# Reordering the period boundary of a 16-batch pipeline: the Q transform before w's transposes, and the banks of the transposed y exchanged

## The chip, the cores and the metric

The kernel runs on one core of a Trainium2 chip. The metric is the device time in microseconds (us) of the whole program, the median of several executions. The engines are named as the profile names them: PE (TensorE, with PEld for its weight loads), DVE (VectorE), ACT (ScalarE), POOL (GpSimd) and SP (SyncE, which issues the DMAs).

## The reference

The program is two layers of a transformer with gated cross attention, on x of 16 batches x 128 positions x 1024 channels. Only the first layer is touched by the change:

```
x = x + tanh(g_xattn[0]) * autocorrelation(layernorm(x), ctx, ctx)   # 8 heads; FFT over the 128 positions
x = x + tanh(g_ffn[0])   * routed_lora_ffn(layernorm(x))             # 1024x1024 weight, 8 experts of rank 16
x = x + tanh(g_xattn[1]) * attention(ctx, layernorm(x), ctx)         # second half of the program
x = x + tanh(g_ffn[1])   * clamped_lora_ffn(layernorm(x))            # second half of the program

autocorrelation: corr = ifft(fft(q) * conj(fft(k))); the 9 largest of each channel -> softmax weights w
                 out  = sum over the 9 of w_i * v shifted by idx_i (as a product of spectra)
routed_lora_ffn: base = y W^T + b;  p = softmax(y R^T + rb) (15 logits), its 8 largest kept
                 h = y A^T (8 experts x 16), weighted by the experts' p;  out = base + 2 (h B)
```

## The kernel before, in words

The program has two functions. `correlation_and_routed_ffn` does the first layer for all 16 batches and leaves x2 in device memory; `attention_and_clamped_ffn` does the second. Only the first is changed. Each of its batches is one tile of 128 positions x 1024 channels. Fourier transforms are matmuls with constant matrices. Most products are made in three matmuls of split operands (`exact3`, L83 to L85): hi is the value rounded to fp32r, lo the remainder. The split needs ACT (copy to hi) and then DVE or POOL (subtract to get lo).

The work is a software pipeline over periods. In period b four batches are in flight: the loads and V spectra of b+2, the correlation of b+1, the weights' spectrum and inverse transform of b, and the FFN of b-1. Each engine has an order of its own, written out by hand in a function `period(b, s)`, and waits on semaphores. There is no planner. Periods -2 to 1 and 14 to 16 are written out; 2 to 13 are a loop of two periods a turn.

Names that matter here. PE: `weights_back` (L831) transposes w, two halves of four transposes, into ps_b; `q_cyc` is the Q transform, six matmuls of 512 columns into ps_a; `a_and_router` is 24 matmuls of 144 columns into ps_h (router logits and h); `w_spectrum` makes w's spectrum; `transpose_h` (L881) transposes the weighted h; `transpose_y` (L856) transposes the normalised x1, called y, at the end of the period, first half into bank ps_t and second half into bank ps_h. ACT: `yt_out` (L478) copies the transposed y to its hi part, `wt_out` (L403) the same for w, `scale_w` (L485) scales w in eight instructions, four for each half, and `x_sum` (L413), `c_high` (L472), `x_squares` (L417) prepare batch b+2. DVE: `yt_low` (L662), `wt_low` (L568), `products` (L578, L580), `parts` (L636 to L639), `logits` (L668), and a chain of small router steps, of which each waits for the one before: L682, L686, L690, L694, L699, and `weigh_h` (L706), which writes h_w. POOL: `c_low` (L363), `x_rstd`, `x1_bias` (L319), `z_half` (L327, L329), `q_low` (L323), in this order.

PE cannot start `transpose_h` before DVE has written h_w, and all PE work behind it waits too, since PE runs its list in order.

Of the kernel before, what the change touches and what calls it, by code (L numbers as in the profile page):

```python
# [12 lines left out]
P = 128  # L13
KT = D // P
# [66 lines left out]
def exact3(nc, out, stat, mov, start, stop):  # L81

    nc.tensor.matmul(out, stat[1], mov[0], start=start, stop=False)  # L83
    nc.tensor.matmul(out, stat[0], mov[1], start=False, stop=False)  # L84
    return nc.tensor.matmul(out, stat[0], mov[0], start=False, stop=stop)  # L85


def correlation_and_routed_ffn(nc, x, ctx_in, g_x, g_f, w_t, bias, ar_t, rb, b_t, emap, consts, x2_dram):
# [8 lines left out]
    with ctx:  # L97
        def sb(name, shape, dt=FP):
            return ctx.enter_context(nc.sbuf_tensor(name, shape, dt))

        def pb(name, cols):
            return ctx.enter_context(nc.psum_tensor(name, [P, cols], FP))

        def sem(name):
            return ctx.enter_context(nc.semaphore(name))
# [15 lines left out]
        y = zr  # L121
        x1, x2 = sb("x1", [P, D]), sb("x2", [P, D])
        yh, yl = sb("ln_x1_t_hi", [P, KT, P], FR), sb("ln_x1_t_lo", [P, KT, P], FR)
# [31 lines left out]
        ps_h = pb("ps_h", HALF)  # L155
        ps_a, ps_b = pb("ps_a", D), pb("ps_b", D)
        ps_t = pb("ps_t", HALF)
# [17 lines left out]
        yt_mm, yt_hi, yt_lo, ar_mm = sem("yt_mm"), sem("yt_hi"), sem("yt_lo"), sem("ar_mm")  # L175
# [21 lines left out]
        def has(b):  # L197

            return not isinstance(b, int) or 0 <= b < B

        def at(b, n):

            return isinstance(b, int) and b == n

        def over(b, n):

            return not isinstance(b, int) or b >= n

        def cols(h):
            return slice(h * HALF, (h + 1) * HALF)  # L210

        def blocks(h):
            return range(h * KT // 2, (h + 1) * KT // 2)

        def span(h):
            return slice(h * KT // 2, (h + 1) * KT // 2)

        def blk(g):
            return slice(g * P, (g + 1) * P)
# [173 lines left out]
        def _(act):  # L393
# [5 lines left out]
            def wt_out(b, h):  # L399
                act.wait_ge(wt_mm, 2 * b + h + 1)  # L400
                if over(b, 1):
                    act.wait_ge(w_mm, 2 * b)
                nc.scalar.activation(wth[:, cols(h)], ps_b[:, cols(h)], ACT.Copy).then_inc(wt_hi, 1)  # L403
# [7 lines left out]
            def x_sum(b):  # L411
                act.wait_ge(xq_in, 16 * (b + 1))
                nc.scalar.activation(xq[:, :], xq[:, :], ACT.Copy, accum_out=xsum[:, 0:1]).then_inc(sum_r, 1)  # L413
# [60 lines left out]
            def yt_out(b, h):  # L474
                act.wait_ge(yt_mm, 2 * b + h + 1)
                if over(b, 1):
                    act.wait_ge(main_mm, b)
                nc.scalar.activation(yh[:, span(h), :], (ps_t, ps_h)[h][:, :].rearrange("p (k t) -> p k t", t=P),  # L478
                                     ACT.Copy).then_inc(yt_hi, 1)

            def scale_w(b, h):
                act.wait_ge(ms_r, b + 1)
                act.wait_ge(diff_r, 2 * b + h + 1)
                for g in blocks(h):
                    ins = nc.scalar.activation(c1[:, blk(g)], c1[:, blk(g)], ACT.Copy, scale=ms[:, g:g + 1])  # L485
                ins.then_inc(w_r, 1)

            def period(b, s):
                if at(b, -2):
                    act.wait_ge(consts_in, 32)  # L490
                    nc.scalar.activation(fh[:, :, :], kc[:, 0:N_SPLIT * P].rearrange("p (n f) -> p n f", f=P),
                                         ACT.Copy).then_inc(f_hi, 1)
                if has(b - 1):
                    yt_out(b - 1, 0)
                    yt_out(b - 1, 1)
                if has(b):
                    wt_out(b, 0)
                    wt_out(b, 1)
                if has(b + 2):
                    x_sum(b + 2)  # L500
                    c_high(b + 2)
                    x_squares(b + 2)
                if at(b, -2):
                    act.wait_ge(gates_in, 32)
                    nc.scalar.activation(tg[:, :], gates[:, :], ACT.Tanh).then_inc(tanh_done, 1)
                if has(b + 2):
                    x_ln(b + 2)
                if has(b - 1):
                    router_exp(b - 1)
                if has(b + 2):  # L510
                    q_high(b + 2)
                if has(b + 1):
                    corr_exp(b + 1, 0)
                    corr_exp(b + 1, 1)
                if has(b - 1):
                    ht_out(b - 1)
                if has(b + 2):
                    vr_out(b + 2, s)
                if at(b, -1):
                    split_weights((SPLITS_AT[0], SPLITS_AT[1]))  # L520
                if has(b + 2):
                    vi_out(b + 2, s)
                if at(b, -2):
                    split_weights((0, SPLITS_AT[0]))
                if has(b):
                    x1_ln(b)
                if has(b + 1):
                    scale_w(b + 1, 0)
                    scale_w(b + 1, 1)
                if at(b, -1):  # L530
                    split_weights((SPLITS_AT[1], len(SPLITS)))
# [4 lines left out]
        def _(dve):  # L536
# [122 lines left out]

            def yt_low(b, h):  # L660
                dve.wait_ge(yt_hi, 2 * b + h + 1)
                nc.vector.tensor_tensor(yl[:, span(h), :], (ps_t, ps_h)[h][:, :].rearrange("p (k t) -> p k t", t=P),  # L662
                                        yh[:, span(h), :].bitcast(FP), ALU.subtract).then_inc(yt_lo, 1)

            def logits(b):
# [121 lines left out]
        def _(pe):  # L787
# [19 lines left out]
            def q_cyc(b):  # L807
                pe.wait_ge(q_lo, b + 1)
                if over(b, 2):
                    pe.wait_ge(x1_r, 2 * (b - 1))  # L810
                for h in range(2):
                    ins = transform(ps_a[:, cols(h)], Q_CYC, qh, ql, cols(h))
                ins.then_inc(q_mm, 1)
# [36 lines left out]
            def transpose_y(b):  # L850
                for h in range(2):
                    pe.wait_ge(y_r, 2 * b + h + 1)
                    if over(b, 1) and h == 0:
                        pe.wait_ge(ht_lo, b)
                    for k in range(4):
                        ins = nc.tensor.transpose((ps_t, ps_h)[h][:, blk(k)], y[:, blk(4 * h + k)],  # L856
                                                  cst[:, IDENT - N_SPLIT, :])
                    ins.then_inc(yt_mm, 1)

            def a_and_router(b):  # L860
                pe.wait_ge(yt_lo, 2 * (b + 1))
                if not over(b, 1):
                    pe.wait_ge(stage_lo, len(SPLITS))
                for k in range(KT):
                    ins = exact3(nc, ps_h[:, 0:AR], (yh[:, k, :], yl[:, k, :]), (arh[:, k, :], arl[:, k, :]),
                                 k == 0, k == KT - 1)
                ins.then_inc(ar_mm, 1)
# [22 lines left out]
            def period(b, s):  # L890
                if at(b, -2):
                    pe.wait_ge(consts_in, 32)
                    pe.wait_ge(f_lo, 1)
                if has(b):
                    weights_back(b)
                if has(b + 1):
                    q_cyc(b + 1)
                if has(b - 1):
                    a_and_router(b - 1)
                if has(b):  # L900
                    w_spectrum(b, 0)
                if has(b + 1):
                    correlate(b + 1)
                if has(b - 1):
                    ffn_main(b - 1, range(0, 1))
                if has(b):
                    w_spectrum(b, 1)
                if has(b - 1):
                    ffn_main(b - 1, range(1, 3))
                    transpose_h(b - 1)  # L910
                if has(b):
                    inverse(b, 0)
                if has(b - 1):
                    ffn_main(b - 1, range(3, 4))
                if has(b + 2):
                    v_re(b + 2)
                if has(b):
                    inverse(b, 1)
                if has(b - 1):
                    ffn_main(b - 1, range(4, 5))  # L920
                if has(b + 2):
                    v_im(b + 2)
                if has(b - 1):
                    ffn_main(b - 1, range(5, 8))
                    lora(b - 1)
                if has(b):
                    transpose_y(b)

            periods(pe, period)


# [753 lines left out]
```

## Time and profile before

| | |
|---|---|
| median of 3 runs | 1366.94 us (1366.92 to 1368.96) |
| the profiled execution | 1368.35 us, of which its span 1366.5 us |
| first layer | from 0 to about 573 us of the span |
| PE, DVE, ACT, POOL busy | 92%, 73%, 53%, 44% of the span |
| one period of the loop | 31.9 us (y's transposes start at 208.99 and 240.89 us) |
| PE clock granted, mean | 0.97 |

A row of the timeline gives the start of an instruction (or of a run of equal ones, "x4"), its duration, engine, line, operation and tiles; in brackets stands how long the engine had been idle and what ended that. PE instructions overlap in their rows, so the time that one costs is the distance of two starts, called a slot below. Tiles have the names of the trace: ln_x_t is the transposed y, corr_a_less is c1 (w before its transpose), z_re is also y.

### The profile page before, as it was taken

Reading aid. Unit: us, or ns where it says so; the run is one execution under the profiler, and the core shown is the slowest. Engines: PE = TensorE matmul, PEld = TensorE weight load, DVE = VectorE, ACT = ScalarE, POOL = GpSimd, SP = SyncE. Lnnn points to the kernel's source line nnn. Section 1 sums busy time; section 2 is a strip of 40 time slices with the busy share of each in tenths; the row PEclk is TensorE's granted clock in tenths of the full one; section 3 lists DMA queues with packets and bytes.
Section 4 is the critical chain, followed back from the end, with each engine's and each line's share of the span. In section 5 each row is a group of like instructions: output and inputs, shape, how many; then the busy total and the mean of one; then the engine's idle time right before and its main releaser. Section 6 shows DMA issues by size and latency. Waiting matters only on the chain.

```text
span 1366.5 us, 23345 instructions
## 1 busy us (share of the span) xinstructions
PE 1258.2 (92%) x7360; PEld 1085.6 (79%) x7360; DVE 999.2 (73%) x2243; ACT 727.6 (53%) x1449; POOL 598.9 (44%) x583
## 2 busy tenths in 40 slices
PE   3589999999999999657999999999999999999976
PEld 2467777777777776546899989999999999999975
DVE  3788888888888886267776677667866776677642
ACT  5755555555555532056656555655555555555521
POOL 2555555555555543144453345334533453345310
PEclk9799999999999999888999999999999999999997
DMA  6322232333222220132111011101111111111000
GB/s 236 109 70 86 88 97 87 100 108 107 91 85 85 85 54 31 64 139 93 47 47 47 31 61 46 46 31 61 48 44 33 59 56 36 39 54 62 1 16 31
DMA packets 42683, 92.64 MB, mean 68 GB/s; under 512 B 4752, under 2 KB 22288, under 8 KB 42640
## 3 DMA queue, kind: packets, MB, share of 16 engines
q1 hardware_dynamic: 42640, 92.11, 21.0%
q8 instruction: 22, 0.36, 0.1%
q14 instruction: 21, 0.17, 0.0%
HBM read 62.67 MB, written 16.78 MB: 58 GB/s over the span
## 4 chain that ended last, share of the span: by engine, by line
PE 40%; DVE 10%; issue 4%; ACT 2%; POOL 0%; DVEq 0%; DMA 0%; POOLq 0%; ACTq 0%
PE ps_t L1544 6%; PE ps_f L83 6%; PE ps_f L85 6%; PE ps_f L84 6%; PE ps_o L83 3%; PE ps_o L85 3%; PE ps_o L84 3%; DVE neg_row_max L1365 3%; PE ps_s L83 3%; PE ps_s L84 3%; PE ps_s L85 2%; DVE probs_t_lo L1379 2%; DVE bn L1331 1%; DVE x L1387 1%; DVE y_t_lo L1392 1%
## 5 line engine op out<-in xcount | busy, mean ns | idle before, releaser
L1138 POOL TENSOR_SCALAR probs<-probs,row_inv,tanh_gates 128x1024 f32<-128x1024 f32 x128 | 153.7, 1201 | 228.8 <-DVE row_inv L1372 223.9
L1226 ACT ACTIVATE probs_t_hi<-ps_t 128x512 fp32r<-128x512 f32 x256 | 138.8, 595 | 119.0 <-PE ps_t L1544 118.9
L1365 DVE TENSOR_REDUCE neg_row_max<-ps_s 128x1 f32<-128x1024 f32 x128 | 155.5, 1215 | 61.3 <-PE ps_s L85 61.1
L1217 ACT ACTIVATE probs<-ps_s,neg_row_max 128x1024 f32<-128x1024 f32 x128 | 143.4, 1120 | 58.3 <-DVE neg_row_max L1365 58.3
L1379 DVE TENSOR_TENSOR probs_t_lo<-ps_t,probs_t_hi 128x512 fp32r<-128x512 f32 x256 | 163.8, 681 | 9.7 <-ACT probs_t_hi L1226 9.5
L83 PE MATMUL ps_o<-probs_t_hi,v_t_lo 128*128 128x256 f32 x512 | 152.8, 298 | 3.7 <-DVE x L1387 3.7
L1544 PE MATMUL ps_t<-ident,probs 128*128 128x128 f32 x1024 | 138.7, 277 | 15.0 <-DVE probs_t_lo L1379 8.3
L1544 PEld LDWEIGHTS ps_t<-ident,probs 128*128 128x128 f32 x1024 | 117.3, 141 | 43.9 <-POOL probs L1138 16.6
L85 PE MATMUL ps_o<-probs_t_hi,v_t_hi 128*128 128x256 f32 x512 | 145.6, 284 | 0.0
L84 PE MATMUL ps_o<-probs_t_lo,v_t_hi 128*128 128x256 f32 x512 | 145.5, 284 | 0.0
L83 PE MATMUL ps_f<-a_w_hi,y_t_lo 128*128 128x384 f32 x384 | 134.7, 351 | 3.8 <-ACT ps_f L1260 1.7
L84 PE MATMUL ps_f<-a_w_lo,y_t_hi 128*128 128x384 f32 x384 | 130.6, 340 | 0.0
L85 PE MATMUL ps_f<-a_w_hi,y_t_hi 128*128 128x384 f32 x384 | 130.5, 340 | 0.0
L83 PE MATMUL ps_s<-q_hi,c_lo 128*128 128x512 f32 x256 | 103.5, 404 | 16.9 <-POOL q_lo L1122 15.9
L83 PE MATMUL ps_ffn<-w_hi,ln_x_t_lo 128*128 128x512 f32 x256 | 114.2, 446 | 0.0
L83 PEld LDWEIGHTS ps_o<-probs_t_hi,v_t_lo 128*128 128x128 f32 x512 | 98.2, 192 | 6.0 <-issue 4.8
L84 PE MATMUL ps_s<-q_lo,c_hi 128*128 128x512 f32 x256 | 101.8, 398 | 0.0
L85 PE MATMUL ps_s<-q_hi,c_hi 128*128 128x512 f32 x256 | 101.0, 394 | 0.0
L85 PE MATMUL ps_ffn<-w_hi,ln_x_t_hi 128*128 128x512 f32 x256 | 100.7, 394 | 0.0
L84 PE MATMUL ps_ffn<-w_lo,ln_x_t_hi 128*128 128x512 f32 x256 | 99.9, 390 | 0.0
L84 PEld LDWEIGHTS ps_o<-probs_t_lo,v_t_hi 128*128 128x128 f32 x512 | 98.6, 193 | 0.0
L85 PEld LDWEIGHTS ps_o<-probs_t_hi,v_t_hi 128*128 128x128 f32 x512 | 98.5, 192 | 0.0
(208 smaller groups left out, 3230.4 us busy)
## 6 DMA issues: line engine op xcount, KB each, us to landing
x_ln<-in_x SPq DMA_DIRECT2D x16, 512.0 KB, 3.4
ctx<-in_ctx SPq DMA_DIRECT2D x16, 512.0 KB, 4.1
x_res<-in_x SPq DMA_DIRECT2D x16, 512.0 KB, 4.0
x_dram<-x SPq DMA_DIRECT2D x16, 512.0 KB, 2.9
x2in<-x_dram SPq DMA_DIRECT2D x16, 512.0 KB, 3.2
ctx_stage<-in_ctx SPq DMA_DIRECT2D x16, 512.0 KB, 4.1
ctx_stage<-in_ctx_t SPq DMA_DIRECT2D x16, 512.0 KB, 3.8
out<-z SPq DMA_DIRECT2D x16, 512.0 KB, 2.7
```

Of the source, the lines that this page charges most:

```text
L83: nc.tensor.matmul(out, stat[1], mov[0], start=start, stop=False)
L84: nc.tensor.matmul(out, stat[0], mov[1], start=False, stop=False)
L85: return nc.tensor.matmul(out, stat[0], mov[0], start=False, stop=stop)
L1138: nc.gpsimd.tensor_scalar(pr[n % 2][:, :], pr[n % 2][:, :], rinv[:, n:n + 1], tg[:, 0:1], ALU.mult, ALU.mult).then_inc(prob_r, 1)
L1217: nc.scalar.activation(pr[n % 2][:, :], ps_s[n % 2][:, :], ACT.Exp, bias=nmx[:, n:n + 1], accum_out=rsum[:, n:n + 1]).then_inc(exp_r, 1)
L1226: nc.scalar.activation(pth[g % 2][:, 4 * h:4 * h + 4, (n % GT) * P:(n % GT + 1) * P], ps_t[h][:, :].rearrange("p (k t) -> p k t", t=P), AC ...
L1331: ch.add(nc.vector.bn_stats(bn[:, h, :], src[:, cols(h)]))
L1365: nc.vector.tensor_reduce(nmx[:, n:n + 1], ps_s[n % 2][:, :], AX.X, ALU.max, negate=True).then_inc(max_r, 1)
L1379: nc.vector.tensor_tensor(ptl[g % 2][part], ps_t[h][:, :].rearrange("p (k t) -> p k t", t=P), pth[g % 2][part].bitcast(FP), ALU.subtract). ...
L1387: nc.vector.tensor_tensor(x3[s][:, part], ps_o[:, 0:GC], x2[s][:, part], ALU.add).then_inc(x3_r, 1)
L1392: nc.vector.tensor_tensor(yl[:, 4 * h:4 * h + 4, :], ps_t[h][:, :].rearrange("p (k t) -> p k t", t=P), yh[:, 4 * h:4 * h + 4, :].bitcast(F ...
L1544: ins = nc.tensor.transpose(ps_t[h][:, k * P:(k + 1) * P], src, ident[:, :])
```

## The change

PE starts a period with the Q transform of b+1 instead of the transposes of w. The transposed y's first half goes to ps_h and its second to ps_t, so the wait for `ht_lo` (the transposed h in ps_t has been read) moves to the second half. `a_and_router`, which writes to ps_h, waits for the lo part of y's first half alone, and for the second half's before its fifth of eight steps. ACT reads out y's first half at the end of the same period, between the two halves of `scale_w`, and only the second half at the start of the next. No instruction is added or removed.

```diff
 def yt_out(b, h):                                            # ACT
-    nc.scalar.activation(yh[:, span(h), :], (ps_t, ps_h)[h][:, :].rearrange("p (k t) -> p k t", t=P),
+    nc.scalar.activation(yh[:, span(h), :], (ps_h, ps_t)[h][:, :].rearrange("p (k t) -> p k t", t=P),
                          ACT.Copy).then_inc(yt_hi, 1)
...
                 if has(b - 1):                               # ACT, start of its period
-                    yt_out(b - 1, 0)
                     yt_out(b - 1, 1)
                 if has(b):
                     wt_out(b, 0)
...
                 if has(b + 1):                               # ACT, end of its period
                     scale_w(b + 1, 0)
+                if has(b):
+                    yt_out(b, 0)
+                if has(b + 1):
                     scale_w(b + 1, 1)
...
 def yt_low(b, h):                                            # DVE: (ps_t, ps_h)[h] -> (ps_h, ps_t)[h]
...
             def transpose_y(b):                              # PE
                 for h in range(2):
                     pe.wait_ge(y_r, 2 * b + h + 1)
-                    if over(b, 1) and h == 0:
+                    if over(b, 1) and h == 1:
                         pe.wait_ge(ht_lo, b)
                     for k in range(4):
-                        ins = nc.tensor.transpose((ps_t, ps_h)[h][:, blk(k)], y[:, blk(4 * h + k)],
+                        ins = nc.tensor.transpose((ps_h, ps_t)[h][:, blk(k)], y[:, blk(4 * h + k)],
...
             def a_and_router(b):                             # PE
-                pe.wait_ge(yt_lo, 2 * (b + 1))
+                pe.wait_ge(yt_lo, 2 * b + 1)
...
                 for k in range(KT):
+                    if k == KT // 2:
+                        pe.wait_ge(yt_lo, 2 * b + 2)
...
+                if has(b + 1):                               # PE, start of its period
+                    q_cyc(b + 1)
                 if has(b):
                     weights_back(b)
-                if has(b + 1):
-                    q_cyc(b + 1)
                 if has(b - 1):
                     a_and_router(b - 1)
```

## Rows read from the trace of the kernel before

**Rows 1.** Windows: stretch, length, busy time of each engine (instructions), granted clock, DMA share, GB/s.

```profile
145.00:500.00 355.00, 349.17 (x1846) 278.44 (x1844) 315.26 (x885) 200.18 (x405) 188.04 (x177) 1.00 0.30 91
```

**Rows 2.** Waits from 100 to 500 us: who waited for whom, total, times, longest.

```profile
PE ps_t L881 <- DVE h_w L706: 6.1, 12, 0.6
```

**Rows 3.** PE timeline around the transpose of h, a period of the loop.

```profile
225.18 0.39 PE L85 MATMUL ps_ffn<-w_hi,ln_x_t_hi 128*128 128x512 f32 x1
...
227.13 1.02 PE L847 MATMUL ps_a<-z_im,cst 128*128 128x512 f32 x2
```

**Rows 4.** PE timeline at the same place of period 14, which has no wait there.

```profile
512.30 0.39 PE L85 MATMUL ps_ffn<-w_hi,ln_x_t_hi 128*128 128x512 f32 x1
...
513.49 1.02 PE L847 MATMUL ps_a<-z_im,cst 128*128 128x512 f32 x2
```

**Rows 5.** DVE timeline, the router steps of the same loop period.

```profile
216.50 0.69 DVE L636 TENSOR_TENSOR z_re<-ps_b,v_re 128x512 f32<-128x512 f32 x1 [0.86 <-PE ps_b L85]
...
220.98 0.70 DVE L686 TENSOR_SCALAR p_kept<-logits_less,p_inv 128x15 f32<-128x15 f32 x1
221.71 1.22 DVE L690 TENSOR_TENSOR p_kept<-p_kept,p_exp 128x15 f32<-128x15 f32 x1
222.97 2.43 DVE L694 TENSOR_TENSOR p_onehot<-onehot,p_kept 128x120 f32<-128x120 f32 x1
...
225.75 0.29 DVE L706 TENSOR_TENSOR h_w<-ps_h,expert_w 128x128 f32<-128x128 f32 x1
```

**Rows 6.** POOL timeline of the same stretch.

```profile
218.03 2.36 POOL L319 TENSOR_TENSOR x<-x,gbias 128x1024 f32<-128x1024 f32 x1
220.36 1.29 POOL L327 TENSOR_TENSOR z_re<-z_re,k_cyc 128x512 f32<-128x512 f32 x1
221.61 1.29 POOL L329 TENSOR_TENSOR z_im<-z_im,k_cyc_swapped 128x512 f32<-128x512 f32 x1
222.86 2.39 POOL L323 TENSOR_TENSOR q_lo<-x_ln,q_hi 128x1024 fp32r<-128x1024 f32 x1
```

**Rows 7.** DVE timeline of period 14, where POOL has nothing under way.

```profile
508.57 0.28 DVE L694 TENSOR_TENSOR p_onehot<-onehot,p_kept 128x120 f32<-128x120 f32 x1
```

**Rows 8.** DVE and POOL timelines, a later stretch of the loop period.

```profile
229.31 0.86 DVE L594 MAX8 top_next<-exp_corr 128x8 f32<-128x128 f32 x4
...
229.34 1.30 POOL L329 TENSOR_TENSOR z_im<-z_im,k_cyc_swapped 128x512 f32<-128x512 f32 x1
```

**Rows 9.** PE timeline at the period boundary.

```profile
208.99 0.60 PE L856 MATMUL ps_t<-cst,z_re 128*128 128x128 f32 x4
...
209.86 1.11 PE L831 MATMUL ps_b<-cst,corr_a_less 128*128 128x128 f32 x8
210.73 0.48 PE L83 MATMUL ps_a<-q_hi,f_lo 128*128 128x512 f32 x1
...
212.22 0.23 PE L83 MATMUL ps_h<-ar_hi,ln_x_t_lo 128*128 128x144 f32 x1
```

**Rows 10.** ACT timeline at the period boundary.

```profile
207.62 2.65 ACT L485 ACTIVATE corr_a_less<-corr_a_less,top_sum 128x128 f32<-128x128 f32 x8 [0.38 <-POOL corr_a_less L367]
210.17 0.57 ACT L478 ACTIVATE ln_x_t_hi<-ps_t 128x512 fp32r<-128x512 f32 x1
...
212.08 1.06 ACT L413 ACTIVATE x_ln<-x_ln 128x1024 f32<-128x1024 f32 x1
```

**Rows 11.** PE timeline of the last two periods, 15 and 16.

```profile
527.97 0.33 PE L83 MATMUL ps_h<-ar_hi,ln_x_t_lo 128*128 128x144 f32 x1 [1.15 <-DVE ln_x_t_lo L662]
...
556.27 0.34 PE L83 MATMUL ps_h<-ar_hi,ln_x_t_lo 128*128 128x144 f32 x1 [1.70 <-DVE ln_x_t_lo L662]
```

**Rows 12.** Windows of PE: stretch, length, busy (instructions), granted clock, DMA; early period 0, then period 15.

```profile
56.00:57.00 1.00, 1.00 (x4) 0.50 0.95 381
...
532.00:533.00 1.00, 1.00 (x5) 0.50 0.00 0
```

**Rows 13.** PE timeline of period 0.

```profile
59.05 0.50 PE L83 MATMUL ps_b<-w_time_hi,f_lo 128*128 128x512 f32 x1 [1.19 <-DVE w_time_lo L568]
```

More of the change, by code:

```diff
@@ L661, in yt_low @@
                 dve.wait_ge(yt_hi, 2 * b + h + 1)
-                nc.vector.tensor_tensor(yl[:, span(h), :], (ps_t, ps_h)[h][:, :].rearrange("p (k t) -> p k t", t=P),
+                nc.vector.tensor_tensor(yl[:, span(h), :], (ps_h, ps_t)[h][:, :].rearrange("p (k t) -> p k t", t=P),
                                         yh[:, span(h), :].bitcast(FP), ALU.subtract).then_inc(yt_lo, 1)
```

## The prediction

> **What bounds the kernel now.** I read the windows first: from 145 to 500 us, most of the first layer, PE is busy 349.17 of 355.00 us at the full granted clock [rows 1]. DVE is second with 315 us. So PE's list of work is the period, and only what makes PE wait, or what makes PE's list longer, can change the time. The view of waits then shows one wait of PE for another engine that comes back in every period of the loop: the transpose of h waits for DVE's h_w, 12 times from 100 to 500 us, 6.1 us in all [rows 2]. What such a wait costs is more than its idle time. From the last FFN matmul ahead of it to the same inverse-transform matmul behind it 1.95 us pass in the loop [rows 3], and 1.19 us in period 14, where nothing is waited for [rows 4]. That is 0.76 us lost for a row that shows 0.5 us idle, so I add 0.24 us to each: 6.1 + 12 x 0.24 = 9.0 us.
>
> Next, why h_w is late. In the loop three tiny DVE steps take 0.70, 1.22 and 2.43 us [rows 5]; the last of them takes 0.28 us in period 14 [rows 7]. Put beside POOL's rows, each ends within 0.15 us of the end of one large POOL instruction: L686 ends at 221.68 and POOL's z_re at 221.65; L690 at 222.93 and z_im at 222.90; L694 at 225.40 and q_lo at 225.25 [rows 5, 6]. Each step finds a POOL instruction under way, waits for its end, and by the time the next step is ready the next POOL instruction has begun. So h_w comes 0.65 us after the end of the third POOL instruction from the one that L686 meets. It meets z_re by a narrow margin: L686 starts at 220.98, and the instruction ahead of z_re, x1_bias (L319), ended at 218.03 + 2.36 = 220.39, only 0.59 us sooner [rows 5, 6].
>
> **The change, part by part.** (1) `a_and_router` no longer waits for both halves. In the loop PE starts it at 212.22, right where the Q transform's slots end [rows 9], so it was not late: gain 0 there. If it had been late, the half that it no longer waits for would be worth at most 0.6 us a period, so 0 to -0.6 a period, taken as 0.
>
> (2) The Q transform first. The slots in front of `a_and_router` are the same: 8 transposes of y 0.87 us, 8 of w 0.87 us, six Q matmuls 1.49 us [rows 9]. But there is one more change from transposes to split matmuls in a period. The first Q matmul behind transposes is 0.48 us long where others are 0.39 us [rows 3, 9], so I take 0.1 us a period (bounds 0 and 0.15), 14 times: +1.4 us.
>
> (3) The delay of w's read-out, which matters most. Count from the start of y's transposes (208.99). Before, ACT came to `x_sum` at 212.08, 3.09 us later [rows 9, 10]. After: the Q transform ends at 0.87 + 1.49 = 2.36, the first four transposes of w end 0.60 us later, at 2.96, and ACT starts `wt_out` at about 2.99. ACT is free by then: it can start y's first half when its four transposes end, 0.63; that takes a slot of 0.48 (four such slots lie between 210.17 and 212.08 [rows 10]) and ends at 1.11; four scalings of 0.30 us end at 2.30; y's second half at 2.78. So PE sets the start, two `wt_out` slots follow, and `x_sum` comes at 3.94: 0.85 us later than before. Behind it on ACT stand `c_high` and `x_squares`, and on POOL in order `c_low`, `x_rstd`, `x1_bias`, `z_half`, `q_low`, with no gap from `c_low` on. All of them come 0.85 us later.
>
> (4) What that does to h_w. DVE's steps do not move by 0.85 us: `parts` waits for PE's w_spectrum and DVE stood idle 0.86 us there [rows 5], which takes up the later `wt_low` and `products` (0.6 us). They move only by the 0.1 us of (2). So L686 starts at 221.08, and x1_bias now ends at 220.39 + 0.85 = 221.24. L686 now meets x1_bias, the instruction ahead of z_re. The three steps wait for x1_bias, z_re and z_im (end 222.90 + 0.85 = 223.75), and no longer for q_lo. h_w ends 0.65 us later, at 224.4, where PE comes to the transpose at 225.18 + 0.23 + 0.1 = 225.5. The wait is gone with 1.1 us to spare: -9.0 us. Its price if the margin of 0.16 us fails is the slower rival below. This needs L699 and h_w (L706) to run beside POOL's q_lo. The nearest row: four MAX8, which read one tensor from SBUF, take 0.86 us beside POOL's z_im [rows 8], so they are not held. The Trainium skill says the same in "GPSIMD Reference", Key points: contention is with DVE instructions in a 2-port mode or with two SBUF inputs. By that L699 (one input) and L706 (one of its two in PSUM) are free and L690 and L694 are not; here the rows of L690 and L694 agree with it, and L699 beside a long POOL instruction no row shows.
>
> (5) `yt_out` between the scalings. ACT now waits about a microsecond for y's transposes, with the second half of `scale_w` behind it. PE needs that half only at 2.36 + 0.44 = 2.80 and it ends at 2.4, so cost 0 in the loop; if the cover of the Q transform goes, as in period 15, it costs up to 0.6 us.
>
> (6) Last periods. In 15 and 16 PE waited for DVE's lo part of y with nothing to cover it, 1.15 and 1.70 us [rows 11]. One half instead of two brings this forward by about one ACT slot or DVE step, 0.6 us each: -1.2 us (bounds 0 and -2).
>
> (7) First periods. In period 0 the Q transform ran at half clock (0.50 granted at 56 us [rows 12]) just ahead of w_spectrum, which waited for DVE at 59.05 anyway [rows 13]. It moves into an earlier wait: gain 0, but PE then stands idle up to 59.05, and w_spectrum and the correlation may start at the half clock, up to +3 us. In period 1 its 1.49 us fit into the wait for w: up to -1.5 us, or twice that at the half clock. I take 0, bounds -3 and +3. In period 15 too the clock was granted at 0.50 after the waits of [rows 11] (row of 532 us in [rows 12]); if the shorter waits keep it full, some 3 us more are gained, which I keep for the range.
>
> **What is late next.** With h_w early, DVE runs its later steps up to 1.6 us sooner (226.04 to 224.4) and PE 0.66 us sooner, so DVE is not next; POOL's inputs for the inverse transform are ready over 1 us ahead of PE; ACT's two long read-outs follow PE. The period becomes 31.9 - 0.76 + 0.1 = 31.2 us.
>
> **Sum.** -9.0 + 1.4 - 1.2 + 0 = -8.8 us. Against the profiled execution (span 1366.5 and 1.85 us around it, 1368.35) that is 1359.6; this execution was 1.4 us above the median of 1366.94, so I forecast 1358.1 us.
>
> **Rivals.** A, the slower one: L686 misses x1_bias and still meets z_re. It decides at a shift of POOL against DVE of 0.59 us; I have 0.75. Then h_w comes 0.85 us later than now and PE waits that much longer in 12 periods: +10.2 - 1.2 = +9.0, 1375.9 us. For it: the margin is 0.16 us. Against: both sides hang on PE in every period alike, so it does not drift.
> B: L699 or L706 is held by q_lo. h_w then ends at 225.25 + 0.85 + 0.65 = 226.75, 0.7 us later than now: +8.4 - 1.2 = +7.2, 1374.1 us. Against it: rows 8.
> C: the change does nothing that counts: the boundary was hidden anyway (point 1) and POOL's chain does not shift, because ACT's slots have slack that I do not see. Then 1.4 - 1.2, about 1367.1 us.
> D: the wait for h_w goes, but half of it comes back at another place, for example at x1, which DVE then reaches sooner than PE's inverse transform delivers it: -8.8 + 4.5, about 1362.6 us.
>
> **How the numbers follow.** Forecast 0.72, A 0.11, B 0.04, C 0.07, D 0.06. A measurement of this kernel tells some 0.2% (2.7 us) from no change. Faster by more: forecast and D, 0.78. Within: C, 0.07. Slower: A and B, 0.15. The forecast's own range is 1352.5 to 1362 (half-clock stretches -3.5 to +3, loop term 0 to 0.15). To leave out no more than 2 in 10 the range takes in C and D: 1352.5 to 1367.5 us.
>
> **What would show it.** L694 near 1.2 us instead of 2.43, L686 ending with POOL's L319; no wait at L881 in the loop; starts of y's transposes 31.2 us apart instead of 31.9; ACT idle 1 us ahead of L478's first half; `x_sum` 3.94 us after y's transposes. Wrong if L686 still ends with L327, or if PE's wait at L881 grows, or if a new wait of PE stands in the loop.

## The result, and the profile after

The changed kernel takes 1351.88 us (median of 4 runs, 1349.87 to 1354.66), the kernel before beside it on the same chip 1367.95 us (1366.92 to 1370.96). The ratio is 0.9875, 95% interval [0.9857, 0.9892]: 16 us faster, where 8.8 us were forecast. The time lies 0.6 us below the range. Measured a second time ("changed again" below) it takes 1354.15 us, inside the range, so the two medians of one kernel lie further apart (2.3 us) than the first lies from the range. The profiled execution has a span of 1349.2 us against 1366.5, 17.3 us less.

The windows of the changed kernel, over the same stretch as [rows 1] (same columns):

```profile
145.00:500.00 355.00, 355.00 (x1911) 290.54 (x1909) 309.19 (x912) 199.92 (x410) 194.86 (x181) 1.00 0.30 90
```

PE is busy 355.00 of 355.00 us, where it was 349.17 [rows 1], and works off 1911 matmuls instead of 1846. In the waits of PE from 100 to 490 us no row at all is left; the 6.1 us for h_w [rows 2] are gone. From 490 to 580 us the waits of PE that the change touches are these (who for whom, total, times, longest): one for the lo part of y, where [rows 11] has two, and one for w's second scaled half, 0.97 us, where the kernel before has 0.35 us (in brackets in its row: `[0.35 <-ACT corr_a_less L485]`):

```profile
PE ps_h L83 <- DVE ln_x_t_lo L664: 1.1, 1, 1.1
PE ps_b L833 <- ACT corr_a_less L485: 1.0, 1, 1.0
```

One loop period of the changed kernel in the timeline. First DVE and POOL (they answer to [rows 5, 6]; lines of the file lie 2 higher), then ACT and PE (to [rows 9, 10, 3]), and PE at the end of the FFN matmuls:

```profile
216.32 0.35 DVE L688 TENSOR_SCALAR p_kept<-logits_less,p_inv 128x15 f32<-128x15 f32 x1
216.71 1.23 DVE L692 TENSOR_TENSOR p_kept<-p_kept,p_exp 128x15 f32<-128x15 f32 x1
217.96 1.33 DVE L696 TENSOR_TENSOR p_onehot<-onehot,p_kept 128x120 f32<-128x120 f32 x1
219.33 0.28 DVE L701 TENSOR_REDUCE expert_w<-p_onehot 128x8 f32<-128x120 f32 x1
219.64 0.29 DVE L708 TENSOR_TENSOR h_w<-ps_h,expert_w 128x128 f32<-128x128 f32 x1
...
214.25 2.39 POOL L319 TENSOR_TENSOR x<-x,gbias 128x1024 f32<-128x1024 f32 x1
216.60 1.30 POOL L327 TENSOR_TENSOR z_re<-z_re,k_cyc 128x512 f32<-128x512 f32 x1
217.87 1.28 POOL L329 TENSOR_TENSOR z_im<-z_im,k_cyc_swapped 128x512 f32<-128x512 f32 x1
219.12 2.43 POOL L323 TENSOR_TENSOR q_lo<-x_ln,q_hi 128x1024 fp32r<-128x1024 f32 x1
...
205.05 0.60 ACT L478 ACTIVATE ln_x_t_hi<-ps_h 128x512 fp32r<-128x512 f32 x1 [1.22 <-PE ps_h L858]
207.33 1.09 ACT L403 ACTIVATE w_time_hi<-ps_b 128x512 fp32r<-128x512 f32 x2
208.30 1.06 ACT L413 ACTIVATE x_ln<-x_ln 128x1024 f32<-128x1024 f32 x1
...
204.41 0.60 PE L858 MATMUL ps_h<-cst,z_re 128*128 128x128 f32 x4
206.69 1.04 PE L833 MATMUL ps_b<-cst,corr_a_less 128*128 128x128 f32 x8
210.20 0.44 PE L83 MATMUL ps_b<-w_time_hi,f_lo 128*128 128x512 f32 x1
220.52 0.39 PE L85 MATMUL ps_ffn<-w_hi,ln_x_t_hi 128*128 128x512 f32 x1
220.75 0.27 PE L885 MATMUL ps_t<-cst,h_w 128*128 128x128 f32 x1
235.40 0.60 PE L858 MATMUL ps_h<-cst,z_re 128*128 128x128 f32 x4
```

Read it as the prediction does. L688 starts at 216.32, while x1_bias (L319) is under way, and both end together (216.67 and 216.64). L692 then ends with z_re (217.94 and 217.90), L696 with z_im (219.29 and 219.15): 1.33 us instead of 2.43. L701 and L708 run beside q_lo, 0.28 and 0.29 us, and are not held. L688 meets x1_bias with 0.32 us to spare (216.64 - 216.32) where 0.16 was forecast: counted from y's transposes, DVE comes to it after 11.91 us, 0.08 sooner than before (11.99) and not 0.1 later. h_w is there at 219.93; PE comes to it at 220.75, with no wait. ACT is idle 1.22 us ahead of the first half of y, and x_sum starts 208.30 - 204.41 = 3.89 us after y's transposes (3.94 forecast, 3.09 before). From y's transposes to the next 30.99 us pass, 30.97 in the mean of the loop, where 31.9 passed before and 31.2 was forecast.

The 17.3 us of the profiled executions by place, taken from the starts of y's transposes in each trace (y0 is that of period 0, and so on):

| stretch | before | after | difference | forecast |
|---|---|---|---|---|
| start to y1 | 113.63 | 111.49 | -2.1 | 0 |
| y1 to y13, 12 loop periods | 382.48 | 371.72 | -10.8 | -7.6 |
| y13 to the second half's first load of x2 | 80.03 | 75.94 | -4.1 | -1.2 |
| rest of the span | 790.4 | 790.1 | -0.3 | 0 |

The second pair of traces ("changed again" and "before again") gives -0.5, -10.6, -4.0 and +4.4 us for the same stretches. So the loop and the last periods repeat, and the other two do not. The rest of the span, which the change does not touch, lies between 788.0 and 792.5 us in the fourteen traces; why, no run here shows. The 16 us of the medians therefore hold 14.6 to 14.9 us that both pairs show, and 1 to 1.5 us that no pair settles.

### The profile page after: what moved, and what is told of

Its sections match the earlier page's. It is cut to its first block, busy times and chain, and to the rows that moved or that the text cites. A ratio compares the mean times of both kernels' runs of the same rounds, so it can differ in the third digit from the quotient of the medians.

```text
span 1349.2 us, 23351 instructions
## 1 busy us (share of the span) xinstructions
PE 1250.0 (93%) x7360; PEld 1086.9 (81%) x7360; DVE 981.4 (73%) x2243; ACT 726.8 (54%) x1449; POOL 598.7 (44%) x583
## 4 chain that ended last, share of the span: by engine, by line
PE 40%; DVE 10%; issue 5%; ACT 2%; POOL 0%; DVEq 0%; DMA 0%; POOLq 0%; ACTq 0%
PE ps_t L1548 6%; PE ps_f L83 6%; PE ps_f L85 6%; PE ps_f L84 6%; PE ps_o L83 3%; PE ps_o L85 3%; PE ps_o L84 3%; DVE neg_row_max L1369 3%; PE ps_s L83 3%; PE ps_s L84 3%; PE ps_s L85 2%; DVE probs_t_lo L1383 2%; DVE bn L1335 1%; DVE x L1391 1%; DVE y_t_lo L1396 1%
## 5 line engine op out<-in xcount | busy, mean ns | idle before, releaser
L1548 PEld LDWEIGHTS ps_t<-ident,probs 128*128 128x128 f32 x1024 | 117.8, 141 | 42.2 <-POOL probs L1142 14.6
```

Of the source, the lines that this page charges most:

```text
L1548: ins = nc.tensor.transpose(ps_t[h][:, k * P:(k + 1) * P], src, ident[:, :])
```

## Experiments

An expectation names the engines VectorE (DVE), ScalarE (ACT) and GpSimd (POOL). The two theories at the start: **M** (meeting), the forecast's: w's later read-out shifts POOL's chain against the router's steps, and so the wait for h_w goes; its rival **X**: the Q transform first, or the earlier read-out of y, shortens something by itself and the meeting is a by-product. Periods are distances of y's transposes in the loop. All ratios are to the kernel before, run beside each.

| kernel | median us | ratio, 95% interval | loop period | period 15 |
|---|---|---|---|---|
| before | 1367.95 | - | 31.90 | 29.19 |
| changed | 1351.88 | 0.9875 [0.9857, 0.9892] | 30.97 | 25.80 |
| changed again | 1354.15 | 0.9881 [0.9857, 0.9904] | 30.97 | 25.81 |
| before again (1 run) | 1366.48 | - | 31.89 | 29.11 |
| 1 Q first alone | 1357.00 | 0.9914 [0.9894, 0.9934] | 30.97 | 28.17 |
| 2 all but Q first | 1374.88 | 1.0038 [1.0023, 1.0053] | 32.54 | 25.85 |
| 3 before, q_low later | 1357.64 | 0.9915 [0.9895, 0.9934] | 30.97 | 28.16 |
| 4 changed, x1_bias later | 1375.34 | 1.0044 [1.0027, 1.0062] | 32.69 | 27.60 |
| 5 changed, waits for both halves | 1377.80 | 1.0063 [1.0041, 1.0084] | 32.70 | 29.27 |
| 6 changed, ACT's order of before | 1354.06 | 0.9878 [0.9861, 0.9895] | 30.97 | 25.99 |
| 7 before, one copy more | 1372.72 | 1.0019 [1.0006, 1.0031] | 32.10 | 28.85 |
| 8 before, three copies more | 1379.51 | 1.0061 [1.0042, 1.0080] | 32.51 | 26.59 |
| 9 before, five copies more | 1370.92 | 1.0002 [0.9989, 1.0015] | 31.07, 32.38 | 28.19 |
| 10 changed, both halves in 15 and 16 | 1356.32 | 0.9890 [0.9874, 0.9907] | 30.97 | 28.92 |

**1. The Q transform first, alone**

```diff
 def period(b, s):                                            # PE of the kernel before
+                if has(b + 1):
+                    q_cyc(b + 1)
                 if has(b):
                     weights_back(b)
-                if has(b + 1):
-                    q_cyc(b + 1)
```

> The kernel before with one edit: PE does the Q transform before w's transposes. Theory M (the gain of the loop is the meeting of VectorE's router steps with other GpSimd instructions, set off by w's read-out 0.85 us later): w's read-out still waits for the same transposes, so the loop period is 30.97 us as in the changed kernel, L694 near 1.3 us, no wait for h_w; 10 to 14 us faster than before, missing only what the last two periods give. Rival X (the exchange of banks and the split of the wait for y's lo part give the gain): the period stays near 31.9 us, or falls by 0.1, and the time moves by under 3 us.

The loop period is that of the changed kernel to the hundredth. The swap brings the whole gain of the loop; the medians lie 11.6 us apart; what the other parts add (1357.0 to 1352-1354) lies outside the loop: from y13 to the first load of x2 80.53 us pass here and 75.94 in the changed kernel.

**2. Everything but the Q transform**

The changed kernel with w's transposes ahead of the Q transform again.

> The changed kernel with w's transposes ahead of the Q transform again. Theory M: the second half of w's scaling now stands behind y's read-out on ScalarE and nothing of PE covers it, so PE waits some 1.1 to 1.3 us for it each period; the wait for h_w is hidden by that delay; period 32.2 to 32.4 us, 2 to 5 us slower than before in the loop, less 1 to 4 in the last periods: 1365 to 1371. Rival X: faster than before by most of the 16 us.

Slower than before, and by more than was expected (1374.88 us and a period of 32.54, where 1365 to 1371 and 32.2 to 32.4 were). PE's waits from 100 to 490 us in this kernel:

```profile
PE ps_b L833 <- ACT corr_a_less L485: 11.7, 12, 1.0
```

And its timeline in one loop period, PE and DVE:

```profile
214.05 0.66 PE L833 MATMUL ps_b<-cst,corr_a_less 128*128 128x128 f32 x4 [0.97 <-ACT corr_a_less L485]
...
224.68 0.27 DVE L688 TENSOR_SCALAR p_kept<-logits_less,p_inv 128x15 f32<-128x15 f32 x1
226.24 2.44 DVE L696 TENSOR_TENSOR p_onehot<-onehot,p_kept 128x120 f32<-128x120 f32 x1
```

The second half of `scale_w` now stands on ACT behind y's first half, and without the Q transform as cover PE waits 0.97 us for it in each of 12 periods. DVE is late by more than that (L688 starts 13.08 us after y's transposes, in the changed kernel 11.91), and L696 still meets q_lo with 2.44 us. This is the price that step 5 named for a lost cover (it said up to 0.6 us), here in every period; in the changed kernel it is paid once, in period 15, where the Q transform has ended: 0.97 us against 0.35 before, 0.62 more.

**3. The third meeting taken away alone: POOL's q_low one step later, in the kernel before**

```diff
 # POOL of the kernel before
+                    z_half(b, 1)
...
-                    z_half(b, 1)                             # it stood behind q_low
```

> The kernel before, PE and ScalarE untouched; on GpSimd q_low (L323) goes behind the second z_half. Theory M: the third router step finds no long GpSimd instruction to wait for (L694 near 0.3 us instead of 2.43), h_w comes over 1.5 us sooner, PE's wait for it is gone: period 31.05 to 31.15 us, 9 to 11 us faster than before. Rival X, and any theory in which the order at the period's boundary matters: no change, within 2 us.

The timeline of this kernel, DVE, POOL and then PE:

```profile
218.74 0.30 DVE L686 TENSOR_SCALAR p_kept<-logits_less,p_inv 128x15 f32<-128x15 f32 x1
219.07 1.22 DVE L690 TENSOR_TENSOR p_kept<-p_kept,p_exp 128x15 f32<-128x15 f32 x1
220.33 0.28 DVE L694 TENSOR_TENSOR p_onehot<-onehot,p_kept 128x120 f32<-128x120 f32 x1
...
217.71 1.30 POOL L327 TENSOR_TENSOR z_re<-z_re,k_cyc 128x512 f32<-128x512 f32 x1
...
206.86 0.60 PE L856 MATMUL ps_t<-cst,z_re 128*128 128x128 f32 x4
207.73 1.04 PE L831 MATMUL ps_b<-cst,corr_a_less 128*128 128x128 f32 x8
208.52 0.48 PE L83 MATMUL ps_a<-q_hi,f_lo 128*128 128x512 f32 x1
212.64 0.43 PE L83 MATMUL ps_b<-w_time_hi,f_lo 128*128 128x512 f32 x1
```

Nothing of the change is in this kernel. L686 still meets z_re (both end at 219.0) and L690 z_im, as before; only q_lo is out of L694's way, which takes 0.28 us as in period 14 [rows 7]. Again 30.97 us. It settles two sizes. PE's order of kinds is that of before here, and from y's transposes to w_spectrum 212.64 - 206.86 = 5.78 us pass, in the changed kernel 210.20 - 204.41 = 5.79 us: one more change from transposes to split matmuls costs nothing. And w's eight transposes take 208.52 - 207.73 = 0.79 us, while they took 210.73 - 209.86 = 0.87 us in the same order before [rows 9]: 0.08 us of that was a wait, which no row of the waits showed; ACT's scaling of w ended at 207.62 + 2.65 = 210.27 [rows 10], in the middle of these transposes.

**4. The meeting taken away from the changed kernel**

```diff
 # POOL of the changed kernel
-                if has(b - 1):
-                    x1_bias(b - 1)                           # 2.4 us
...                                                           # z_half(b, 0)
+                if has(b - 1):
+                    x1_bias(b - 1)
```

> The changed kernel; on GpSimd x1_bias (L319) goes behind the first z_half, nothing else. Theory M: the three router steps now meet z_im, x1_bias and q_low, h_w ends at about 17.7 us after y's transposes where PE comes at 16.3, and PE waits 1.4 us again: period about 32.5 us, 14 to 19 us slower than the changed kernel, so within 4 us of the kernel before. Rival X: unchanged against the changed kernel, about 16 us faster than before.

PE's waits from 100 to 490 us, and below them the timeline of DVE and of POOL's x1_bias:

```profile
PE ps_t L885 <- DVE h_w L708: 16.9, 12, 1.4
```

```profile
225.88 0.50 DVE L688 TENSOR_SCALAR p_kept<-logits_less,p_inv 128x15 f32<-128x15 f32 x1
226.42 2.34 DVE L692 TENSOR_TENSOR p_kept<-p_kept,p_exp 128x15 f32<-128x15 f32 x1
228.79 2.42 DVE L696 TENSOR_TENSOR p_onehot<-onehot,p_kept 128x120 f32<-128x120 f32 x1
...
226.32 2.41 POOL L319 TENSOR_TENSOR x<-x,gbias 128x1024 f32<-128x1024 f32 x1
```

L692 now meets x1_bias and takes 2.34 us. The wait for h_w comes back, 16.9 / 12 = 1.41 us a period, and with the 0.24 us of the first part of the prediction that is 1.65 of the 1.72 us by which the period grows. The kernel is slower than before although all parts of the change are in it, by 6.7 us, where at most 4 were expected. The expected period, some 32.5 us, was 0.2 us short. With experiment 3, which has none of them and the loop period of the changed kernel, X falls.

**5. The changed kernel, a_and_router waits for both halves**

```diff
-                pe.wait_ge(yt_lo, 2 * b + 1)
+                pe.wait_ge(yt_lo, 2 * (b + 1))
```

> The changed kernel, but a_and_router waits for the lo part of both halves of y before its first step. Theory M: y's second half is subtracted 3.6 us after y's transposes start and PE comes at 3.1, so PE waits 0.5 us each period; that delays VectorE's router steps by 0.5 us against GpSimd, more than the 0.3 us by which L688 now still meets x1_bias, so they meet z_re, z_im and q_lo again and PE waits 1 us for h_w: period 32.4 to 32.7 us, 1370 to 1377 us, slower than the kernel before. Rival Y (the split of the wait only shortens the last periods): period 31.0 to 31.5, 1353 to 1360 us.

The timeline of one loop period, PE, DVE and POOL:

```profile
214.23 0.34 PE L83 MATMUL ps_h<-ar_hi,ln_x_t_lo 128*128 128x144 f32 x1 [0.35 <-DVE ln_x_t_lo L664]
...
223.07 0.99 DVE L688 TENSOR_SCALAR p_kept<-logits_less,p_inv 128x15 f32<-128x15 f32 x1
225.35 2.43 DVE L696 TENSOR_TENSOR p_onehot<-onehot,p_kept 128x120 f32<-128x120 f32 x1
...
220.40 2.39 POOL L319 TENSOR_TENSOR x<-x,gbias 128x1024 f32<-128x1024 f32 x1
222.73 1.30 POOL L327 TENSOR_TENSOR z_re<-z_re,k_cyc 128x512 f32<-128x512 f32 x1
```

This is rival A on the chip. PE's row shows 0.35 us idle, but it starts `a_and_router` 0.6 us later than in the changed kernel (3.67 and 3.07 us after y's transposes), and DVE's steps come as much later (12.51 and 11.91): L688 starts at 223.07, 0.28 us after x1_bias ended (222.79), holds until z_re ends (224.03), and L696 meets q_lo. A wait whose row shows 0.35 us costs 1.7 us a period and 24 to 26 us in all; rival A had put the miss at 1375.9 us, 1377.8 was measured, 0.8 us over the top of what experiment 5 expected.

**6. The changed kernel with ACT's order of before** (y's first half read out behind both scalings)

> The changed kernel with ScalarE's order of before: both halves of w are scaled, then both halves of y are read out at the start of the next period. Theory M: with the Q transform first neither order is late in the loop: period 30.97 us, 1350 to 1355 us, the same as the changed kernel; what it has over the Q transform alone comes from the split wait in the last periods. Rival Z (the read-out between the scalings gives the last 5 us): 1355 to 1359 us, like the Q transform alone.

The same time and the same loop period as the changed kernel: moving the read-out does nothing in the loop (step 5: 0). In period 15 it brings 0.2 us (25.99 and 25.80). With it the split wait is needed (experiment 5), without it the Q transform alone does as well (experiment 1).

**7, 8, 9. Where the edge lies: copies on ACT ahead of x_sum, in the kernel before**

```diff
 def x_sum(b):                                                # ACT
+                for i in range(n):                           # n = 1, 3, 5
+                    nc.scalar.activation(junk[:, i * P:(i + 1) * P], cst[:, IDENT - N_SPLIT, :], ACT.Copy)
```

> The kernel before with one copy of 128x128 more on ScalarE ahead of x_sum in each period (its output is overwritten), about 0.3 us. Theory M: GpSimd's chain comes 0.3 us later, under the 0.59 us that L686 needs to meet x1_bias, so the same three instructions are met, later: h_w and the period 0.3 us later, 32.2 us, 3 to 5 us slower than before. Rival (ScalarE's 0.3 us is hidden, as ScalarE is busy 56%): no change.

> The same with three copies, about 0.9 us. Theory M: 0.9 us is over the 0.59 us, L686 meets x1_bias, L694 z_im instead of q_lo: the wait for h_w goes, period 30.97 to 31.1 us, 9 to 12 us faster than before although work was added. Rival (delay adds up): 10 us slower; rival (hidden): no change.

> The kernel before with five copies ahead of x_sum. Three of them took 0.60 us, not 0.9, and left L688 (L686 of before) starting as x1_bias ended; five are 1.0 us. Theory M: x1_bias now ends about 0.4 us after L688's start, so L688 meets it: L696 near 1.3 us, wait for h_w gone, period 30.97 to 31.1 us, 9 to 13 us faster than before. Rival D (added work on ScalarE costs one for one, as one and three copies did): period 32.9 us, 12 to 16 us slower than before.

One copy costs 0.20 us of ACT and 0.2 us a period, as the mechanism wants while L686 still meets z_re. Three and five missed what was expected of them. Three copies are only 0.60 us, not 0.9. L688 (L686 of before) of experiment 8 and POOL's x1_bias and z_re:

```profile
224.39 1.32 DVE L688 TENSOR_SCALAR p_kept<-logits_less,p_inv 128x15 f32<-128x15 f32 x1
...
222.05 2.38 POOL L319 TENSOR_TENSOR x<-x,gbias 128x1024 f32<-128x1024 f32 x1
224.39 1.29 POOL L327 TENSOR_TENSOR z_re<-z_re,k_cyc 128x512 f32<-128x512 f32 x1
```

It starts at 224.39, and x1_bias ends at 224.43 with z_re begun at 224.39: missed by nothing, and the whole price paid, +0.6 us a period. So a shift of 0.60 us is still too little, where rival A put the point of decision at 0.59; at 1.0 us, in the periods of experiment 9 below that have no wait, L688 meets x1_bias. Five copies (1.0 us) should have been well past it. The loop alternates between 31.07 and 32.38 us instead. Two periods in a row of experiment 9, first ACT's read-out of y, its copies and PE's transposes of y, then DVE and POOL:

```profile
181.88 0.57 ACT L480 ACTIVATE ln_x_t_hi<-ps_t 128x512 fp32r<-128x512 f32 x1
212.42 0.58 ACT L480 ACTIVATE ln_x_t_hi<-ps_t 128x512 fp32r<-128x512 f32 x1
183.78 1.11 ACT L413 ACTIVATE squares<-cst 128x128 bf16<-128x128 f32 x5
214.32 1.12 ACT L413 ACTIVATE squares<-cst 128x128 bf16<-128x128 f32 x5
...
180.69 0.60 PE L858 MATMUL ps_t<-cst,z_re 128*128 128x128 f32 x4
211.76 0.60 PE L858 MATMUL ps_t<-cst,z_re 128*128 128x128 f32 x4
...
192.68 0.45 DVE L688 TENSOR_SCALAR p_kept<-logits_less,p_inv 128x15 f32<-128x15 f32 x1
223.65 1.29 DVE L688 TENSOR_SCALAR p_kept<-logits_less,p_inv 128x15 f32<-128x15 f32 x1
...
221.26 2.39 POOL L319 TENSOR_TENSOR x<-x,gbias 128x1024 f32<-128x1024 f32 x1
```

In the first the copies start 3.09 us after y's transposes and x_sum (184.78) 4.09, a shift of 1.0 us: L688 meets x1_bias (0.45 us), no wait for h_w. In such a period h_w is there 1.83 us sooner (15.70 and 17.53 us after y's transposes), while the period itself is only 1.31 us shorter. DVE's later steps gain the same, and behind them POOL and ACT's scaling of w, so that ACT reads out y 0.66 us after y's transposes in the next period and not 1.19. There the copies start only 214.32 - 211.76 = 2.56 us after them, and x_sum (215.32) 3.56. x1_bias ends 0.49 us later than before and L688 starts 0.11 sooner (11.89 and 11.88 us after y's transposes, in the kernel before 11.40 and 11.99): a shift of 0.60 us against each other, as with three copies, and L688 misses x1_bias (which ends at 223.65, where L688 starts). The wait is back, DVE's later steps come late again, ACT gets its distance again, and so on. The way from DVE over POOL to ACT is argued from the order of the work and these times; no run changed it alone. In the order of before w's read-out hangs on the end of its scaling and not on PE, and shifts with the state of the loop (in experiment 3, without the wait, x_sum starts 2.56 us after y's transposes in every period). With the Q transform first, `wt_out` waits for transposes that PE does late, and the distance is 3.89 us in every period. That is why the change is stable where the copies are not.

**The two kernels again**

> The changed kernel again, for a second trace: the loop period is 30.97 us; open is whether period 15 (y's transposes 14 to 15) is again without a stretch at half clock, 25.8 us, or has one, 27 to 29 us. 1349 to 1356 us.

> The kernel before again, for a second trace: the loop period is 31.90 us; period 15 is 26.6 us without a stretch at half clock, 28 to 29.3 us with one. If it has one in this trace as in the first, the clock there hangs on the kernel's waits; if not, on the run. 1366 to 1371 us.

Both loop periods repeat, and so does the difference at the end: period 15 of the changed kernel has the full clock again, that of the kernel before the half clock (granted 0.50) from about 529 us on.

**10. The last two periods alone: both halves awaited in periods 15 and 16 of the changed kernel**

```diff
-                pe.wait_ge(yt_lo, 2 * b + 1)
+                pe.wait_ge(yt_lo, 2 * b + (2 if isinstance(b, int) and b >= 14 else 1))
```

> The changed kernel, but in periods 15 and 16 alone a_and_router waits for both halves of the lo part of y, as before. Periods 0 to 14 are those of the changed kernel, so the interval of the loop stays at 30.97 us. Theory of the waits: PE waits one ACT slot longer in period 15 (about 0.6 us) and the wait of period 16 grows from 1.10 to 1.70 us, and that is all: +1.2 us, about 1354 us where the changed kernel gave 1351.9 and 1354.2, period 15 at 26.4 to 26.6 us and no stretch at half clock in it. Theory of the clock: the longer wait in period 15 is what lets the granted clock fall to 0.50 there, as it did in seven of the eight traces without the split wait: period 15 takes 28 us or more, and the kernel loses 3 to 4 us against the changed one, about 1356 to 1358 us. If neither the waits nor the period grow, the split wait has no part in the gain of the last periods.

The windows of PE in this kernel (stretch, length, busy, granted clock, DMA):

```profile
522.00:523.00 1.00, 1.00 (x4) 0.50 0.00 0
548.00:549.00 1.00, 1.00 (x4) 0.50 0.00 0
```

Its waits of PE from 490 to 580 us:

```profile
PE ps_h L83 <- DVE ln_x_t_lo L664: 2.3, 2, 1.7
```

The windows of the changed kernel at the same places:

```profile
522.00:523.00 1.00, 1.00 (x6) 1.00 0.00 0
548.00:549.00 1.00, 1.00 (x6) 1.00 0.00 0
```

The waits grow by 2.3 - 1.1 = 1.2 us, just what step 6 had for the split. But period 15 grows from 25.80 to 28.92 us, and from y15 to the first load of x2 25.84 us pass instead of 21.99: 7.0 us together. The other 5.8 us are clock, granted at 0.50 in a stretch of each period. The span is 5.3 us longer, the median 2.2 and 4.4 us above the two of the changed kernel. The runs of the two kernels overlap (1352.99 to 1358.36 and 1349.87 to 1355.68 us), so the medians alone do not tell the waits from the clock; it is the trace that does, for one execution.

## Why the prediction was right in kind and wrong in size

The mechanism stands, link by link: x_sum 0.80 us later (0.85), L688 meets x1_bias, L696 at 1.33 us, no hold at L701 and L708, no wait at the transpose of h (experiment 4 takes the meeting with x1_bias away and the gain goes with it; experiment 3 takes away the one with q_lo alone and gets the same period). Step 1 (no gain in the loop from the split wait) and step 5 (0 for the moved read-out) held too, with one addition: the two belong together, as experiment 5 shows. The margin on which it hung was 0.32 us and not 0.16, because step 2 was wrong to the safe side: the forecast had DVE 0.1 us late, and it came 0.08 early. That part was luck. No rival came about. A's price was met in experiment 5 and its point of decision nearly in experiment 8; against B, L701 ran beside q_lo in 0.28 us; against C, the period fell by 0.93 us; against D, no wait of PE is left in the loop. "GPSIMD Engine Reference", Key points, of the Trainium skill has contention for VectorE instructions with two SBUF inputs, and here L692 and L696 with two are held and L701 with one is not. L688, with one tile and a scalar for each row, was held too (0.99 and 1.32 us); whether that is the page's other case, a 2-port mode, no row shows.

Wrong was the size: 8.8 us were forecast and 16 came. Three terms of the sum failed, all to the same side. Step 6 is the largest single one: it left the clock out of the sum and missed 2.9 us. The two of the loop, steps 2 and 4, missed 3.2 us together (1.4 and 1.8):

- **Step 2.** +1.4 us for one more change from transposes to split matmuls, 0.1 us a period. It measures 0 (5.79 against 5.78 us, experiment 3). The 0.48 us of the first Q matmul is its duration in the row, not its slot.
- **The loop term -9.0 us of step 4 counted the wait that has a row and not those that have none.** 12 x 0.76 us is met. But PE lost more in slots that show no idle row: w's transposes by 0.08 us (PE waited for the second half of the scaling; experiment 3), and two slots around the second inverse transform by about 0.09 us together: one just behind the end of DVE's last `parts` (L639, 229.20), from 229.38 to 229.66, 0.28 us and not 0.24, and the inverse transform itself, 231.73 - 230.83 = 0.90 us against 0.86 us after, where POOL's z_im ended at 230.64. Both are short in experiment 3 too, where DVE and POOL are early; that it was these two that PE waited for is argued from the rows, not tested. 0.76 + 0.08 + 0.09 = 0.93 us is the whole difference of the periods (31.90 to 30.97). Over 12 intervals it is 10.8, not 11.2 us, since the first of them took 31.56 us before.
- **Step 6, the last periods: -4.1 instead of -1.2 us, because of the clock.** The split is worth the 1.2 us that were worked out (experiment 10), though in period 15 the wait for w's second half takes some of it back in PE's rows. Before, period 15 ran partly at 0.50 [rows 12], and took 29.19 us; in experiment 8, which has the same waits and the full clock there, it takes 26.59, so the clock cost 2.6 us. The waits brought 0.8 us more in this period (26.59 to 25.80) and 0.6 in the next (22.60 to 21.99 us up to the first load of x2); 0.1 us fell in period 14. In nine traces in which period 15 waits for both halves eight have such a stretch (experiment 8 has none: 26.59 us); in five with the split none has. The prediction saw that the clock might stay full (step 7) and kept 3 us for the range instead of the sum. It was the larger part. What exactly tips the clock stays open: experiment 8 has the longer wait and the full clock, and in period 16 experiment 2, with the split, has a stretch at 0.50 where the kernel before has none until the last 2 to 3 us.

Step 7 had 0 with bounds of 3 for the first periods. In the profile of the changed kernel they gave 2.1 us, in the second profile of the same kernel next to nothing (y1 at 111.49 and 113.74 us; before 113.63 and 114.27). Two things are in it. From y0 to y1 the kernels with the Q transform first take 33.75 to 33.93 us (32.81 and 32.88 in two traces in which the full clock was back sooner in period 1, and 35.48 in experiment 4, where the wait for h_w is back), the kernel before 35.26 and 35.21: 1.3 to 1.5 us less, about the 1.49 us put into the wait for w that step 7 gave. And y0 scatters from 78.3 to 81.6 us whichever order PE has, so what the first periods give on balance is not settled better than 0 to 2 us.

Put together, the forecast lacked 3.2 us in the loop (10.8 - 7.6), 2.9 us in the last periods (4.1 - 1.2) and 0 to 2 us in the first. With the loop right alone it would have been some 1355 us, inside its range; with the clock's 2.6 us as well some 1352.3, about where the first measurement lies. That the time came to lie beyond the range by 0.6 us and not just within it is also the scatter of the first periods and of the rest of the span.

## What to carry to other kernels

When a small instruction of one engine takes as long as the rest of a large one of another, look at which large one it meets: the chain behind it jumps by a whole instruction, and the edge can be reached from either side, by delay as well as by haste. Look for the cheapest way there: one moved line on POOL (experiment 3) gave the same loop as the change. And here the shift lasted where both sides hung on the same engine (PE); where they did not, in experiment 9, the gain itself moved the meeting.

PE's idle rows were a lower bound of what PE lost (0.5 us shown and 0.76 lost, 0.35 shown and 0.6 lost). Compare slots of equal work between periods before saying that a wait costs what its row shows.

## What the runs showed of the hardware

- A DVE step that finds a large POOL instruction under way can wait for its end even for 128x15 elements: 0.35, 0.99 and 1.32 us for L688, 1.22 and 2.34 us for L692, up to 2.44 us for L696 (128x120). In the last periods, with nothing under way on POOL, they take 0.23, 0.17 and 0.28 us. A TENSOR_REDUCE (128x120) and the product with one operand in PSUM ran beside q_lo in 0.28 and 0.29 us.
- A copy of 128x128 on ACT behind others costs 0.20 us, so three were not 0.9 us.
- A change between transposes and split matmuls on PE costs nothing that can be measured (5.79 and 5.78 us for the same work in two orders).
- In one trace (experiment 10) 1.2 us of longer waits of PE in two short periods came with 7.0 us there, since the granted clock was 0.50, the lower of its two levels, for a stretch in both.
